# A transformer decoder layer on eight cores: direct SBUF spread, fp32 output-side weights, per-batch tail buffers and new orders

## The edit

- Spread: each part of q and k goes from SBUF straight into its rows of `stack`, every fourth partition (`spread`), six transfers for a batch. `stack` is cleared once for each slot (`blank`: 128 partitions of 4,096 elements), since it now has unused rows, and is 64 rows high for each half.
- Maxima: negated in the reduction, turned once for a batch (`turn`) as one fp32r value, and sent by four direct transfers (`shift`) into one row for each half. High and low parts of the maxima are gone.
- Wo, Wr, Wkf and Wvf stay whole in fp32 and their inputs are not split (`tokens_out`, `rows_out`); `Wvf` is halved on GpSimd. The bias of the cross attention is a further row of the product `zz`.
- The tail's buffers exist once per batch, and the waits between batches on them are gone. Two wide banks stay; `PV` and all other products share four small banks.
- The third layer norm of each batch is applied on ScalarE as scale and bias (`move`, `norm`).
- New orders on all engines; the late weights are loaded later; the 80 idle products are gone; inputs are laid out by partition.

```diff
 SP_ORDER = """
-    lsr0 square0 wq0 wk0 cols0 x0 ctx0 ctx1 wf0 x1 wvo0 wx0 x2 whole0 small0 parts0 parts0.1 stack0 parts1.1
+    wq0 lsr0 square0 x0 wk0 cols0 wv0 x1 wx0 small0 x2 spread0.2 spread0 spread0.4 spread0.5 spread0.3 spread0.1
+    ctx2 ctx1 spread1 spread1.2 x3 spread1.5 spread1.1 spread1.4 spread1.3 wo0 res0 ctx0 wxv0 shift0 spread2.1
...
 PE_ORDER = """
-    lsr0 fold0 bias0 q0 k0 k1 q1 wx0 k2 S0.2 S0 S0.3 v0 S0.5 S0.1 v1 c0 S0.4 q2 T0 T0.3 vx0 T0.2 k3 S1.3 S1.2 q3 S1
...
-    z3 xx2 warm0.4 warm1.4 warm2.4 warm3.4 xt3 warm4.4 sc3 kf2 g3 rf2 zz3 vf2 warm5.4 warm6.4 warm7.4 warm8.4 xx3
+    lsr0 fold0 bias0 q0 k0 wx0 v0 q1 k1 v1 S0.2 S0 k2 S0.4 S0.3 q2 S0.1 S0.5 k3 S1.2 S1 S1.4 S1.3 c0 T0.2 T0 S1.1
...
+    zz0 T3 sc1 z2 kx3 T3.3 vx2 PV3 T3.4 g1 T3.1 zz1 T3.5 xt2 PV3.1 xx0 vx3 sc2 z3 kf0 g2 rf0 zz2 xt3 xx1 sc3 vf0 xx2
+    g3 kf1 zz3 rf1 kf2 vf1 xx3 rf2 vf2 kf3 rf3 vf3
 DVE_ORDER = """
-    lsrc0 folded0 weight0.1 biasc0 qlo0 klo0 weight0.2 weight0.3 zero0 klo1 qlo1 weight0.4 weight0.5 wxc0 max0.2
+    blank1 blank0 lsrc0 folded0 biasc0 weight0.1 weight0.2 qlo0 klo0 bvrep0 blank2 wxc0 qlo1 max0.2 max0 klo1 max0.4
...
-        SPLIT = ("Wq", "Wk", "Wv", "Wo", "Wr", "Wkf", "Wvf")
+        SPLIT = ("Wq", "Wk", "Wv")
...
+            def spread(n, part):
+
+                s, w = part % 2, part // 2
+                if n < RING:
+                    sp.wait_ge(stack_cleared[n], 1)
                 if n >= RING:
                     sp.wait_ge(t_filled, CHUNKS * (n - RING + 1))
...
+                which = ((0, 0, 1), (0, 1, 0))[s][w]
+                sp.wait_ge(v_[("q_lo", "k_lo")[s]] if which else a_[("q_hi", "k_hi")[s]], n + 1)
+                dst = stack[slot_of(n)][w:P:STEP, s].bitcast(F32).rearrange("p (j a) t -> p j (a t)", a=KC)
+                sp.dma_start(dst, parts[s][:, which].bitcast(F32).rearrange("p a t -> p (a t)")).then_inc(parts_spread[s], 16)
+
+            def shift(n, part):
+
+                sp.wait_ge(row_turned, n + 1)
+                r = n % TAIL
+                for b in range(P // BLOCK):
+                    dst = stack[slot_of(n)][SHIFT_ROW:P:STACK_ROWS, 0].bitcast(F32) \
+                        .rearrange("g j (i b t) -> g b (j i) t", i=NT, t=BLOCK)[:, b]
+                    sp.dma_start(dst, shift_turned[r][BLOCK * b:BLOCK * (b + 1), :]).then_inc(shift_loaded[r], 16)
...
+            def bank_free(what, n, part=0):
...
+                if i >= BANKS:
+                    other, m, half = BANK_USERS[i - BANKS]
+                    pe.wait_ge(yu_turned[half] if other == "PV" else READ[other], m + 1)
...
+            def tokens_out(bank, src, w):
+
+                for j in range(NT):
+                    for k in range(KC):
+                        last = nc.tensor.matmul(bank[:, j * C:(j + 1) * C], src[:, k, j * P:(j + 1) * P], wT[w][:, k, :],
+                                                start=(k == 0), stop=(k == KC - 1))
+                return last
...
+        def blank(eng, ops, n, part):
+
+            ops.memset(stack[n][:].bitcast(F32), 0.0).then_inc(stack_cleared[n], 1)
...
+            def norm(n, i):
+
+                t, ready = ((x1, (x1_ready,) * NT), (x2, (x2_ready,) * NT), (x3, x3_ready))[i]
+                act.wait_ge(moved_done[i], n + 1)
+                for j in range(NT):
+                    last = nc.scalar.activation(t[n][:, j, :], t[n][:, j, :], ACT.Identity,
+                                                bias=moved[n][:, i, j:j + 1], scale=rstd[n][:, i, j:j + 1])
...
+            def turn(n, part):
+
+                for c in range(CHUNKS):
                     dve.wait_ge(max_done[c], n + 1)
+                if n >= TAIL:
+                    dve.wait_ge(shift_loaded[n % TAIL], (n // TAIL) * 16 * (P // BLOCK))
+                nc.vector.transpose(shift_turned[n % TAIL][:], row_max[:].bitcast(F32)) \
+                    .then_inc(row_turned, 1)
```

## The program it belongs to

```python
# x: (32, 256, 256), ctx: (32, 120, 256), 16 heads of 16, low rank 32
q, k, v = split_heads(x @ Wq.T + bq), split_heads(x @ Wk.T + bk), split_heads(x @ Wv.T + bv)
q_lr = einsum('bhtd,hdr->bhtr', q, Wq_lsr); k_lr = einsum('bhtd,hdr->bhtr', k, Wk_lsr)
attn = softmax(where(causal, -inf, q_lr @ k_lr.T / sqrt(32)))
x = layernorm(x + merge_heads(attn @ v) @ Wo.T + bo)

wq, wk, wv = qkv_w[:C], qkv_w[C:2*C], qkv_w[2*C:]          # cross attention, whole width
a = softmax((x @ wq.T) @ (ctx @ wk.T).T * SCALE); a = where(mask == 0, 0, a)
o = swapaxes(a @ (ctx @ wv.T), 1, 2).reshape(B, N, C)
x = layernorm(x + o @ proj_w.T + proj_b)

x_prev = x shifted by one token
xr, xk = mu_r * x + (1 - mu_r) * x_prev, mu_k * x + (1 - mu_k) * x_prev
x = layernorm(x + sigmoid(xr @ W_r) * (square(relu(xk @ W_k)) @ W_v))
```

## The kernel as it stood

| | before |
|---|---|
| median of 3 runs (range) | 190.66 us (188.87 to 191.97) |
| span of the profiled execution, slowest core | 190.1 us |
| spans of the 8 cores | 179.0 to 190.1 us |
| TensorE busy | 149.0 us, 78% |
| VectorE busy | 122.5 us, 64% |
| ScalarE busy | 64.6 us, 34% |
| GpSimd busy | 41.4 us, 22% |
| DMA moved | 20.29 MB, mean 107 GB/s |

### Profiler output for the unedited kernel

How to read it: one execution, slowest core, us unless ns; L and a number is a source line. 1 busy time by engine, 2 the same in 40 slices (tenths; PEclk the granted TensorE clock), 3 DMA queues, 4 the chain that set the end, 5 groups by cost and what they waited for, 6 DMA issues and landing times.

```text
span 190.1 us, 3550 instructions; the slowest of 8 cores (179.0 to 190.1 us)
## 1 busy us (share of the span) xinstructions
PE 149.0 (78%) x1300; PEld 118.6 (62%) x1300; DVE 122.5 (64%) x279; ACT 64.6 (34%) x121; POOL 41.4 (22%) x51
## 2 busy tenths in 40 slices
PE   2674900789997989099999999989989866897980
PEld 1573900678875766076877657678768764695860
DVE  1335700748461799603639899899799798778863
ACT  2103101202126262051225545766566511731420
POOL 0042850000002020020032012261425442522001
PEclk9999685576699999955569999999999999999997
DMA  4799931796699579691830100200020100010101
GB/s 117 176 299 239 300 120 50 161 297 207 124 174 220 219 182 315 182 197 32 176 71 3 36 7 0 60 7 3 3 59 2 47 11 2 0 60 0 55 0 55
DMA packets 14378, 20.29 MB, mean 107 GB/s; under 512 B 3642, under 2 KB 9658, under 8 KB 14331
## 3 DMA queue, kind: packets, MB, share of 16 engines
q1 hardware_dynamic: 14169, 19.57, 40.5%
q0 software_dynamic: 192, 0.49, 1.2%
HBM read 12.59 MB, written 7.47 MB: 106 GB/s over the span
## 4 chain that ended last, share of the span: by engine, by line
PE 31%; issue 23%; DMA 14%; DVE 12%; POOL 8%; SPq 5%; ACT 4%; POOLq 0%; DVEq 0%; ACTq 0%
PE ps_wide L531 7%; PE ps_m L497 6%; DMA parts_dram<-parts 6%; PE ps_m L488 5%; SPq L337 4%; POOL rstd L1147 3%; DMA x_in<-in_x_turned 3%; DMA shift_dram<-shift_turned 3%; PE ps_wide L544 3%; DMA stack<-shift_dram 2%; PE ps_m L449 2%; DVE row_max L964 2%; POOL x_res L835 1%; POOL yT_lo L829 1%; ACT parts L695 1%
## 5 line engine op out<-in xcount | busy, mean ns | idle before, releaser
L531 PE MATMUL ps_wide<-stack 53*128 53x128 f32 (+3 forms) x256 | 29.6, 333 | 7.6 <-DMA stack<-shift_dram 4.7
L964 DVE TENSOR_REDUCE row_max<-ps_wide 128x4 f32<-128x1024 f32 (+1 forms) x24 | 28.7, 1212 | 10.2 <-PE ps_wide L544 10.2
L732 ACT ACTIVATE p<-ps_wide 128x1024 f32<-128x1024 f32 x24 | 24.4, 1028 | 30.8 <-PE ps_wide L544 30.7
L531 PEld LDWEIGHTS ps_wide<-stack 51*128 51x128 f32 (+1 forms) x256 | 20.2, 207 | 16.5 <-issue 11.2
L1147 POOL TENSOR_TENSOR rstd<-var,neg_half 128x2 f32<-128x2 f32 x12 | 10.7, 889 | 49.7 <-DVE var L1019 49.6
L823 POOL TENSOR_TENSOR xT_lo<-x_in,xT_hi 128x512 fp32r<-128x512 f32 x4 | 5.0, 1262 | 45.6 <-ACT xT_hi L687 45.6
L577 PE MATMUL ps_o<-p,v_pad 128*32 128x256 f32 (+1 forms) x256 | 12.5, 338 | 0.0
L449 PE MATMUL ps_m<-p 128*128 128x256 f32 x8 | 3.8, 654 | 10.7 <-DVE parts L942 10.7
L673 PE MATMUL ps_m<-idle 128*128 128x256 bf16 x80 | 10.5, 274 | 1.5 <-DVE r_tanh L1097 1.1
L942 DVE SCALAR_TENSOR_TENSOR parts<-ps_m,cols,parts 128x256 fp32r<-128x256 f32 x8 | 3.5, 473 | 12.2 <-ACT parts L695 12.2
L695 ACT ACTIVATE parts<-ps_m,cols 128x256 fp32r<-128x256 f32 x8 | 3.4, 471 | 22.8 <-DMA parts_dram<-parts 21.1
(11 more groups left out here) (152 smaller groups left out, 382.3 us busy)
## 6 DMA issues: line engine op xcount, KB each, us to landing
parts_dram<-parts SPq DMA_DIRECT2D x24, 256.0 KB, 5.7
stack<-parts_dram SPq DMA_DIRECT2D x16, 384.0 KB, 7.0
x_in<-in_x_turned SPq DMA_DIRECT2D x4, 256.0 KB, 7.6
p<-in_weights SPq DMA_DIRECT2D x2, 512.0 KB, 13.2
x_res<-in_x SPq DMA_DIRECT2D x4, 256.0 KB, 3.1
out_x<-sum SPq DMA_DIRECT2D x8, 128.0 KB, 1.8
p<-in_weights SPq DMA_DIRECT2D x1, 768.0 KB, 9.4
p<-in_weights SPq DMA_DIRECT2D x2, 256.0 KB, 4.2
```

The lines of the kernel that those rows point to most:

```text
L531: nc.tensor.matmul(target[:, at_h:at_h + width], stack[slot_of(n)][r0:r0 + rows_n, left, h // 2, rows_at:rows_at + P], stack[slot_of(n)][r ...
L732: nc.scalar.activation(p[:, c, :], wide_of("T", n, c)[:], ACT.Exp).then_inc(exp_done[c], 1)
L964: nc.vector.tensor_reduce(row_max[:, half, :, j0:j0 + nj, tile], wide_of("S", n, c)[:].rearrange("p (g j w) -> p g j w", j=nj, g=2), AX_X, ...
```

## A guess before measuring

Two DRAM round trips were taken to set the order of work, with TensorE and VectorE both binding at 140 to 160 us. Terms: 190.7 - 12 - 4 - 5 - 4 - 3 = 162.7 us; predicted 163 us, 8 in 10 between 152 and 176.

## On the chip

Faster: a run takes 19.9% less time than it did.

| | before | after |
|---|---|---|
| median (range) | 190.61 us (188.87 to 191.97) | 154.13 us (152.42 to 155.99) |
| ratio, 95% interval | | 0.8012 [0.7885, 0.8139] |
| span of the profiled execution | 190.1 us | 150.6 us |
| first to last score product starts | 40.7 to 145.0 us | 27.6 to 106.1 us |
| TensorE idle in the span | 41.1 us | 22.0 us |

What follows compares the result with a forecast made beforehand.

Steps and rivals of the forecast that it cites:

- The first score product: Start of the scores: estimated at about 29 us instead of 40.81 us, 12 us gained by replacing the DRAM round trip.
- The clears that stand first on VectorE: Start of VectorE's order: two clears of 4,096 elements per partition, estimated at 3.9 us each, limiting the early gain.
- The stretch of the scores: Score part of the kernel: gains of 4 us, 5 us and 4 us forecast, 13 together.
- second bubble: Wait for the row maxima returning from DRAM, a 4.72 us transfer that releases TensorE: shrinks by about 4 us.
- the clock: Around 80 to 100 us, granted clock averaging 0.57: less idling before it gives back about 5 us.
- the dense middle: VectorE loses splits, some sums move to GpSimd, TensorE loses filler products but gets longer fp32 ones: 4 us gained.
- The relief of VectorE: Dense middle: VectorE loses the splits of four weights and of the activations, some 20 us in all.
- The estimate of 1.76 us for a product of four fp32 matmuls: Dense middle: a split product of twelve, 1.38 us, becomes four fp32 ones; sixteen times, that adds 6 us.
- The tail: End of the kernel: removed splits shorten the chain, while two GpSimd sums and fp32 are slower; 3 us gained.
- The strongest way to the other side: Start and last 40 us: without fillers the clock halves, clears delay first products; 195 us; slower by over 2%: 0.02.

## Afterwards

### Why the range was right and the reasons only half

The main cause of the measured outcome is that the new orders, on top of direct transfers, hardly ever leave TensorE without work once the scores have begun, and so it also keeps its clock for most of that stretch. Between the first and the last score product it idles 1.3 us of 79.0, against 9.3 of 104.7 before, at a mean granted clock of 0.96 against 0.89. That stretch alone is 25.7 of the 39.5 us between the spans. Both halves of the cause are needed: with the new stages under the old orders of all five queues the kernel took 191.7 us, and with the round trip of q and k through DRAM under the new orders 178.5 us. The direct transfers in the old kernel, with the clears and the later turn that they bring, took 195.8 us, no faster than before. What cover is worth in one place: moving two turned-score chunks of the first batch ahead of the work that stood between them and their maxima took the new kernel from 154.1 to 165.4 us, by one wait of 7.0 us and the low clock after it.

- The time, forecast at 163 us and between 152 and 176: 154.1 us lies inside, near the lower end. The gain of the score stretch, put at half of what it was, brought it there.
- The first score product, forecast at about 29 us with 12 us gained: it started at 27.6, 13.1 us gained. Right in size. The way was a little other than forecast: before, TensorE stood 10.7 us in front of a product that comes ahead of the scores in its order. It waited for VectorE and ScalarE, which could not write the next batch's parts into their one buffer before the save of the first batch's q and k to DRAM had emptied it. So the save bound by holding the buffer, and the read back was not what TensorE waited for. The clears that stand first on VectorE took 3.47 us each where 3.9 was estimated from a smaller one.
- The stretch of the scores, forecast to give 4 us by a smaller second bubble (the wait for the returning maxima), 5 by the clock and 4 in the dense middle, 13 together: this is the step that failed, in size and in what it credits. The stretch gave 25.7 us. The bubble came out as forecast: its wait of 4.7 us is gone. But the forecast priced the low clock of one stretch after 80 us alone, left out the one at 0.50 between 30 and 40 us that reached into the scores (0.67 from 40 to 50 us), and gave the orders no term at all. Idling fell by 8.0 us; the remaining 17.7 us are busy time. An estimate parts them. Mean clocks of 0.89 over 104.7 us and 0.96 over 79.0 make some 23 and 6 us at half speed, and a product of twelve took 2.86 us at the low clock and 1.62 at the high one in the old kernel, so the clock accounts for about 7 us. The other 10 or so are work that no longer runs there: 860 matmul records instead of 950. By the groups of the trace about 60 of these 90 are now in the tail, 12 (net) ahead of the first score product, and the rest are gone.
- The relief of VectorE by some 20 us, taken as part of the gain in the middle: VectorE fell from 122.5 to 106.9 us in the new kernel, with 10.4 us of clears added. But in the old kernel, with Wo, Wr, Wkf and Wvf kept whole in fp32 as the only change, it fell to 110.3 us and the time was 191.2 us, no gain. VectorE was busy and not what TensorE waited for most. The estimate of 1.76 us for a product of four fp32 matmuls was right: 1.73 us.
- The tail, forecast to give 3 us: 0.7 us. The tail did not get shorter; it took in 11.4 us more real TensorE work in the same 44 us. With the new stages under the old orders it took 48.2 us, so fewer steps in the chain did not shorten it by themselves.
- The strongest way to the other side, that without the idle products the clock falls to half in the last 40 us: with the new orders it did not. The granted clock was 1.00 from 106.6 us to the last matmul at 142 us, and the mean of 0.93 for the whole tail comes from the end, where TensorE has nothing left to do. The danger was real all the same: with the old orders and no idle products the clock was 0.80, 0.86 and 0.66 in the three windows of 10 us from 150 us on.

How a wait costs more than its length can be read in the run that moved two chunks: after 7.0 us of waiting the granted clock is 0.62, 0.55 and 0.59 in the three windows of 10 us from 40 us on (0.78, 0.87 and 1.00 without the wait). The level moves between 2.4 and 1.2 GHz, and a product of twelve fp32r matmuls took 2.86 us there and 1.63 us further on in the same run, at full clock. The Trainium skill, TensorE: Matmul & The Clock Gate, in the section "HAM oscillation — how this bites in real kernels", tells of a kernel in which waits for transfers let the clock fall, so that the work behind each wait starts at half rate. This case's traces agree: of the 12.2 us between the two spans (162.8 and 150.6), 6.3 were paid as slow work after the wait.

What stays open: which of the five queues' orders carries most was not separated. Moving five turned-score chunks in TensorE's old order, so that work covered their maxima, gave 4 of the 37.6 us between the old and the new orders (191.7 to 187.5), with one wait of 5.6 us for the maxima left. So the cover of these waits is not most of what the new orders give; that the rest is spread over many places and over the packing of the late stages is argued and not shown. The new per-batch buffers of the tail and the fp32 weights were not taken out of the new kernel, so whether it needs them is not known. No run explains the low clock that the new kernel itself has from about 45 to 53 us, where TensorE is busy throughout.

### What to carry to other kernels

Price a change that removes a transfer by what stands in the order between its source and its user: here it was worth nothing in the old order and 24 us in the one that covers the rest. In this kernel a wait of TensorE cost its length and about as much again in slow work (7.0 us of waiting, 6.3 of slow work), so look for waits first, then for stretches of low clock, and only then at the sum of busy time. Where parts of a change only work together, do not add their terms one by one; ask what the busiest engine will wait for next.

### What the hardware showed that was not expected

- Two chunks moved cost 11.3 us for a wait of 7.0 us, and the granted clock stayed low for most of 30 us though TensorE was busy 9.90 and 10.00 us of 10 in the second and third window.
- With all eight cores at work, TensorE was busy all of the 20 us from 60 to 80 and from 80 to 100 us at a granted clock of 1.00.
- A clear of 4,096 fp32 elements per partition on VectorE took 3,472 ns, 1.18 elements per ns, while one of 512 elements in separate pieces of 16 took 485 ns, 1.06 per ns.
